# An audio tower on eight cores: a channel-major convolution, attention regrouped around the value product, steps of 1, 1 and 2 rows

## What was changed

- The convolution makes channels the partitions: 3 matmuls of 248 columns for each of rows 0 and 1, and 6 for rows 2 and 3 together. Batch norm is then one ScalarE activation with a scale and a bias for each partition (`conv_out`), and TensorE transposes the result back (`h_T`). The `diag_inv` and `shift` products go.
- Loads: `x` of row 0 comes first, ScalarE's queue loads kernel, identity and row 1, and the parameters by row come as one partition that a matmul spreads.
- Attention multiplies the probabilities with z and projects afterwards (`attend`, `project`); the value products in `keys_values` go. Row halves are separate pieces of work.
- VectorE takes `centre_in`, `residual` and ten of the PSUM drains. GpSimd takes `add_products` 0, 1, 3 and 4, and `add_last` 0 and 1. VectorE keeps `add_products` 2 and 5 and `add_last(2)`.
- Steps are 1, 1 and 2 rows, 14 idle matmuls stand between stages (24 at the start as before), and the order of every engine and bank is new.

```diff
-STEP_ROWS = (1, 2, 1)
+STEP_ROWS = (1, 1, 2)
+GROUPS = ((0,), (1,), (2, 3))
+DIRECT = (3,)
...
-            def conv(b, warm=0):
-                ps = free(f"conv{b}", warm)
+            def conv(g, warm=0):
+
+                ps = free(f"conv{g}", warm)
                 pe.wait_ge(s_kq, 1)
...
+                for k in range(TAPS):
+                    for i, b in enumerate(GROUPS[g]):
+                        last = nc.tensor.matmul(ps[C * i:C * i + C, 0:SEQ], kq[:, k, :], xs[:, b, k:k + SEQ],
+                                                start=(k == 0), stop=(k == TAPS - 1))
+                fills(last, f"conv{g}")
+
+            def h_T(g, warm=0):
...
+                for j in range(NJ):
+                    last = nc.tensor.transpose(ps[0:T, j * PG[g]:(j + 1) * PG[g]], hT[g][:, j, :], id_sb[0:PG[g], 0:PG[g]])
+                fills(last, f"h{g}")
...
+            def attend(b, j, warm=0):
+
+                ps = free(f"az{NJ * b + j}", warm)
+                wait_drained(pe, f"pT{NJ * b + j}")
+                for k in range(NJ):
+                    last = nc.tensor.matmul(ps[C * k:C * k + C, 0:T], zneg[b][:, k, :], pT[b][:, k, j * T:(j + 1) * T],
+                                            start=True, stop=True)
+                fills(last, f"az{NJ * b + j}")
+
+            def project(b, j, warm=0):
+
+                ps = free(f"at{NJ * b + j}", warm)
+                wait_drained(pe, f"az{NJ * b + j}")
+                pe.wait_ge(s_vw, 1)
+                fills(nc.tensor.matmul(ps[0:T, 0:2 * C], az[b][:, j, :], vW[:].rearrange("p i c -> p (i c)"),
+                                       start=True, stop=True), f"at{NJ * b + j}")
...
-            pe.wait_ge(s_part, 16)
-            pe.wait_ge(s_chan, 16)
-            inv_rows(); conv(0, warm=1); shift(0); qkv_weights(warm=1); conv(1); shift(1); attn_weights(warm=3)
...
+            conv(0); row_spread(); qkv_weights(); conv(1); h_T(0); h_T(1, warm=5); attn_weights(); conv(2, warm=1)
+            value_weights(); z_T(0, warm=2); h_T(2); keys(0); scores(0, warm=3); z_T(1); keys(1, warm=3); prob_T(1)
+            z_T(2); prob_T(0); scores(1); attend(0, 1); attend(0, 0); keys(2); project(0, 1); project(0, 0); prob_T(3)
+            z_T(3); scores(2); prob_T(2); attend(1, 1); keys(3); attend(1, 0); prob_T(5); scores(3); project(1, 1)
+            project(1, 0); attend(2, 1); prob_T(4); x_T(0); prob_T(7); project(2, 1); attend(2, 0); w1(4)
+            project(2, 0); prob_T(6); w1(0); gate(0); w2(2); attend(3, 0); attend(3, 1); w1(2); w2(0); x_T(1)
+            comb_T(0); project(3, 1); project(3, 0); gate(1); w1(12); w2(1); x_T(2); w1(10); w1(14); w2(6); comb_T(1)
+            w2(5); x_T(3); w1(6); gate(2); w1(18); w1(19); w2_last(0); w2_last(1); w2(9); comb_T(2); out_all(0)
+            w1(23); w1(20); w1(17); w1(22); w1(16); w1(8); w1(21); w2(8); w2(4); w2(10); w2_last(2); w2_last(3)
+            out_first(3); out_all(1); out_all(2); out_last(3)
...
-            relu(5); variance(LN_FFN, 2); add_attention(3); gate_indices(0); stats(LN_FFN, 3); normalise_ffn(2)
...
+            relu(29); normalise_ffn(3); weigh(2); relu(28); weigh(1); weigh(0); gate_scores(2); gate_largest(2)
+            gate_indices(2); gate_difference(2); relu(37); gate_one_hot(2); relu(39); gate_exp_sum(2); weigh_last(0)
+            gate_p1(2); gate_p2(2); gate_parts(2); weigh_last(1); combine(2); weigh(6); weigh(5); finish_half(0)
+            finish(0); relu(47); relu(41); relu(35); relu(44); relu(32); relu(16); relu(17); relu(43); weigh(9)
+            weigh(8); weigh(4); add_products(2); weigh(10); add_products(5); weigh_last(2); add_last(2); weigh_last(3)
+            finish_half(1); finish_half(2); finish(1); finish(2); finish(3)
```

More of the change, by code:

```diff
@@ L28 @@
 STEP_OF = [s for s in range(STEPS) for _ in ROWS_OF[s]]
+GROUP_OF = [g for b in range(NB) for g in range(len(GROUPS)) if b in GROUPS[g]]
+PG = [C * len(rows) for rows in GROUPS]
 NT = [n * NJ for n in STEP_ROWS]
@@ L38, with nth @@
 HANKEL = SEQ + NJ - 1
-XH = ROWS // NJ
 HANKEL_ROWS = 112
 BANKS = [
[L46 to L54, removed]
-]
+    "conv0 zT0 zT1 pT0 at1 s7 at5 xT1 w1_24 w1_21 y5 w1_34 w1_17 out3".split(),
+    "rows vW s0 s2 s4 xT0 at4 y0 w1_37 cT2 w1_35 w1_42 last3".split(),
+    "qkvT k0_0 k1_1 az0 s5 az2 az5 az4 w1_0 w1_5 gate1_0 y1 w1_36 y9 out2".split(),
+    "conv1 h2 at0 s6 w1_8 gate0_1 az7 at7 w1_20 cT1 w1_12 last0 w1_47 w1_32 y10".split(),
+    "h0 az1 zT3 k3_0 at3 w1_1 cT0 w1_25 w1_29 xT3 gate2_1 w1_38 out0 w1_44 y8".split(),
+    "h1 k1_0 s3 pT3 k3_1 at2 gate0_0 w1_4 gate1_1 xT2 y6 w1_41 w1_16 last2".split(),
+    "kkW k0_1 pT1 k2_0 pT2 pT5 pT7 pT6 az6 at6 w1_28 gate2_0 w1_39 w1_46 w1_45 w1_43 out1".split(),
+    "conv2 s1 zT2 k2_1 az3 pT4 w1_9 y2 w1_13 last1 w1_40 w1_33 y4".split(),
+]
+ORDER = {
[27 rows of a table added]
+}
+def nth(kind, *key):
+    return ORDER[kind].split().index(".".join(str(k) for k in key)) + 1
 def in_bank(step):
@@ L102, in audio_tower @@
         proj_sb = chan[0:C, A_PROJ:A_BN]
-        bn_bias, bn_beta, bn_mean, bn_var = (chan[:, A_BN + i:A_BN + i + 1] for i in range(4))
+        bn_twin = sb("bn_twin", [128, 4])
+        bn_of = [chan[0:C, A_BN:A_ALL], bn_twin[C:2 * C, :]]
+        row_one = sb("row_one", [1, R_ALL])
         rowp = sb("rowp", [128, R_ALL])
@@ L112, in audio_tower @@
         kq = sb("kq", [CIN, TAPS, C], BF16)
[L113 to L120, removed]
+        half = sb("half", [128, 2])
+        ones = sb("ones", [1, 128])
+        bn_v = sb("bn_v", [128, 1])
+        bn_t = sb("bn_t", [128, 1])
+        bn_p = [sb(f"bn_p{h}", [C * (h + 1), 1]) for h in range(2)]
+        bn_s = sb("bn_s", [128, 1])
         ln_add = sb("ln_add", [C, 1])
@@ L137, in audio_tower @@
         x_in = sb("x_in", [CIN, NB, ROWS])
-        xs = sb("xs", [CIN, NB, NJ, XH], BF16)
-        h = [sb(f"h{b}", [T, NJ, C]) for b in range(NB)]
+        xs = sb("xs", [CIN, NB, ROWS], BF16)
+        hT = [sb(f"hT{g}", [PG[g], NJ, T]) for g in range(len(GROUPS))]
         hb = [sb(f"hb{b}", [T, NJ, C]) for b in range(NB)]
@@ L162, in audio_tower @@
         o_sb = [sb(f"o{b}", [T, NJ, C]) for b in range(NB)]
-        o_half = [sb(f"o_half{b}", [T, NJ, C]) for b in range(ROWS_OF[-1][0])]
+        o_half = {b: sb(f"o_half{b}", [T, NJ, C]) for b in range(NB) if b not in DIRECT}
         gt, oh1, oh2, c1, c2, m8 = (
@@ L172, in audio_tower @@
         prod = [sb(f"prod{i}", [128, N[i // PAIRS]]) for i in range(STEPS * PAIRS)]
-        total = [sb(f"total{b}", [128, SEQ]) for b in range(ROWS_OF[-1][0])]
+        total = {b: sb(f"total{b}", [128, SEQ]) for b in range(NB) if b not in DIRECT}
         acc = [sb(f"acc{i}", [128, N[i // 2]]) for i in range(STEPS * 2)]
@@ L190, in audio_tower @@
         s_bnv = sem("bn_variance_ready")
+        s_bnt = sem("bn_offset_ready")
         s_bnp = sem("bn_powers_ready")
-        s_bns = sem("bn_shift_chain")
-        s_diag = sem("bn_diagonals_ready")
-        s_ctr = [[sem(f"ln{i}_centred{b}") for b in range(NB)] for i in range(3)]
+        s_bns = sem("bn_shift_ready")
         s_proj = sem("projection_centred_chain")
@@ L198, in audio_tower @@
         s_lnw = sem("ln_matrix_chain")
-        s_kk = sem("keys_ready")
         s_vw = sem("value_matrix_ready")
[L201 to L205, removed]
+        s_sign = sem("signs_ready")
+        s_st = sem("stats_ready")
+        s_ag = sem("moments_ready")
+        s_cin = sem("input_rows_centred")
+        s_cffn = sem("ffn_rows_centred")
+        s_vin = sem("variance_ready")
+        s_pow = sem("rstd_ready")
+        s_z = [sem(f"z_ready{b}") for b in range(NB)]
         s_xn = sem("xn_ready")
         s_hb = sem("hb_ready")
-        s_z = sem("z_ready")
         s_exp = sem("exp_ready")
@@ L258, in first_layer, with half_rows, h_rows @@
             return f"w1_{2 * (SLOTS * s + slot - k) + e2}", slice(256 * k, 256 * k + N[s])
-        def moment(i, b, j):
-            return mv[i][b][:, j, 0:1], rstd[i][b][:, j:j + 1]
+        def half_rows(j):
+            return slice(C * j, C * j + C)
+        def h_rows(b, j):
+            first = j * PG[GROUP_OF[b]] + C * GROUPS[GROUP_OF[b]].index(b)
+            return product(f"h{GROUP_OF[b]}")[0:T, first:first + C]
         out_rows = out.rearrange("b (p j) d -> b p j d", j=NJ)
@@ L319, in free @@
                 bank, k = USE[name]
-                if k > 1:
-                    pe.wait_ge(drained[bank], k - 1)
+                if k > 1 and BANKS[bank][k - 2][0] == "h":
+                    for b in GROUPS[int(BANKS[bank][k - 2][1:])]:
+                        pe.wait_ge(s_hb, nth("residual", b))
+                        pe.wait_ge(s_cin, nth("centre_in", b))
+                elif k > 1:
+                    pe.wait_ge(drained[bank], drains_until(bank, k - 1))
                 keep_busy(psum[bank], warm)
@@ L370, in shift @@
[L370 to L374, removed]
+                for b in GROUPS[g]:
+                    pe.wait_ge(s_sign, nth("sign", b))
```

(128 more changed lines are left out.)

293 lines of the change are left out of this document (140 added, 153 removed), and 27 rows, old and new, of the table ORDER.

## What the kernel has to compute

```python
# x: (32, 250, 128); everything float32
h = conv1d(sign(x), sign(kernel), 3 taps, VALID) + bias        # (32, 248, 64), sign is +1 or -1
h = (h - moving_mean) * rsqrt(moving_var + 1e-3) + beta
a = layernorm(layernorm(h)) * ln1_g + ln1_b
q, k, v = split(a @ qkv_w + qkv_b)
p = softmax(q @ k.T + rel_bias[m - n]) * scale                 # 248 x 248 in each row of the batch
h = h + layernorm(p @ v @ proj_w + proj_b) * ln2_g + ln2_b
y = layernorm(h)
combine = softmax of the 2 largest of (y @ Wg.T + bg), 0 for the other 6 experts
h = h + sum_e combine[e] * (relu(y @ W1[e].T + b1[e]) @ W2[e].T + b2[e])    # 8 experts, hidden 256
```

## Baseline

| what | value |
|---|---|
| time, median of 3 | 65.45 us |
| the profiled execution | 65.62 us, its span 63.8 us |
| TensorE matmul | 56.3 us busy, 88% |
| VectorE | 46.9 us busy, 74% |
| ScalarE | 31.4 us busy, 49% |
| GpSimd | 12.7 us busy, 20% |
| chain that ended last | PE 59%, DMA 12%, DVE 11%, issue 4% |
| weighing of an expert pair on VectorE | 0.73 us for 496 columns, 0.47 us for 248 |
| ReLU of one hidden tile, 248 columns | VectorE 0.465 us, ScalarE 0.469 us |

### Its profile

The page is one execution under the profiler, slowest core; times in us unless marked ns, Lnnn a source line. Parts: engine busy times, 40 slices in busy tenths (PEclk is TensorE's granted clock), DMA queues, the critical chain, the costliest instruction groups (busy, mean ns, idle before and its releaser), DMA issues.

```text
span 63.8 us, 1459 instructions; the slowest of 8 cores (62.3 to 63.8 us)
## 1 busy us (share of the span) xinstructions
PE 56.3 (88%) x431; PEld 37.4 (59%) x431; DVE 46.9 (74%) x228; ACT 31.4 (49%) x101; POOL 12.7 (20%) x25
## 2 busy tenths in 40 slices
PE   5999999799999989999999999993999999999000
PEld 3768889657688769956545655540563464658000
DVE  0186689949467998999799899962899893999200
ACT  2601363599999894599966577700288000000000
POOL 2030079650012627443100000000000000090000
PEclk9999999999999999999999999999999999999998
DMA  0897777300000000000000022301069966000410
GB/s 0 236 217 142 158 221 180 146 10 10 0 5 0 0 0 0 10 0 0 0 0 5 5 57 79 121 35 47 0 222 212 219 184 150 13 0 0 104 23 3
DMA packets 4269, 4.49 MB, mean 70 GB/s; under 512 B 633, under 2 KB 4134, under 8 KB 4262
## 3 DMA queue, kind: packets, MB, share of 16 engines
q1 hardware_dynamic: 3910, 4.13, 25.2%
q10 hardware_dynamic: 352, 0.27, 1.5%
HBM read 4.11 MB, written 0.29 MB: 69 GB/s over the span
## 4 chain that ended last, share of the span: by engine, by line
PE 59%; DMA 12%; DVE 11%; issue 4%; SPq 3%; ACT 2%; DVEq 0%
PE bank L463 15%; PE bank L314 10%; PE bank L477 10%; DMA cbc<-c_dram 9%; PE bank L419 7%; PE bank L401 4%; DMA c_dram<-cT 3%; SPq L279 3%; PE bank L390 3%; PE bank L408 2%; DVE prod L928 2%; DVE prod L936 2%; PE bank L392 1%; PE bank L367 1%; PE bank L429 1%
## 5 line engine op out<-in xcount | busy, mean ns | idle before, releaser
L463 PE MATMUL bank<-xT,w_sb 64*128 64x248 f32 (+1 forms) x96 | 15.2, 454 | 0.0
L615 ACT ACTIVATE hid<-bank,part 128x248 f32<-128x248 f32 (+1 forms) x26 | 12.7, 533 | 4.6 <-PE bank L463 4.5
L477 PE MATMUL bank<-hid,w_sb 128*64 128x248 f32 (+1 forms) x104 | 14.2, 424 | 0.0
L919 DVE TENSOR_SCALAR hid<-bank,part 128x248 f32<-128x248 f32 (+1 forms) x22 | 11.7, 561 | 0.8 <-PE bank L463 0.6
L641 POOL TENSOR_TENSOR rstd<-vin,half 124x2 f32<-124x2 f32 x12 | 8.4, 706 | 16.5 <-DVE vin L766 8.9
L477 PEld LDWEIGHTS bank<-hid,w_sb 128*64 128x64 f32 x104 | 7.1, 137 | 6.2 <-issue 2.7
L463 PEld LDWEIGHTS bank<-xT,w_sb 64*128 64x128 f32 x96 | 8.6, 186 | 3.3 <-issue 1.0
L314 PE MATMUL bank<-const-bfloat16-1.0 128*128 128x256 bf16 x46 | 9.3, 342 | 0.8 <-PEq L1037 0.8
L314 PEld LDWEIGHTS bank<-const-bfloat16-1.0 128*128 128x128 bf16 x46 | 5.4, 122 | 3.0 <-issue 1.1
L671 POOL TENSOR_TENSOR total<-acc,prod 128x248 f32<-128x248 f32 x2 | 1.5, 739 | 25.4 <-DVE acc L951 25.3
L928 DVE SCALAR_TENSOR_TENSOR prod<-bank,part,cbc 128x248 f32<-128x248 f32 (+1 forms) x9 | 5.0, 558 | 1.3 <-PE bank L477 0.7
(11 more groups left out here) (99 smaller groups left out, 76.7 us busy)
## 6 DMA issues: line engine op xcount, KB each, us to landing
cbc<-c_dram SPq DMA_DIRECT2D x8, 124.0 KB, 3.6
cbc<-c_dram SPq DMA_DIRECT2D x4, 248.0 KB, 5.0
w_sb<-in_w1T SPq DMA_DIRECT2D x4, 128.0 KB, 4.1
w_sb<-in_w2T SPq DMA_DIRECT2D x1, 512.0 KB, 6.2
x_in<-in_x SPq DMA_DIRECT2D x4, 125.0 KB, 3.4
out<-o SPq DMA_DIRECT2D x4, 56.0 KB
part<-in_by_part ACTq DMA_DIRECT2D x1, 206.0 KB, 2.6
rowp<-in_by_row SPq DMA_DIRECT2D x1, 116.5 KB, 4.3
```

The source lines that it names most:

```text
L463: last = nc.tensor.matmul(product(name)[:, cols], w1_sb[half_rows(e2), slot, :], xT[s][half_rows(e2), :], start=True, stop=True)
L477: last = nc.tensor.matmul(ps[C * e2:C * e2 + C, 0:cols.stop - cols.start], w2_sb[:, 2 * pair + e2, k, :], hid[2 * (SLOTS * s + slot) + e2] ...
L615: last = nc.scalar.activation(hid[2 * (SLOTS * s + slot) + e2][:], product(name)[:, cols], ACT.Relu, bias=b1_sb[:, unit:unit + 1])
L919: last = nc.vector.tensor_scalar(hid[2 * (SLOTS * s + slot) + e2][:], product(name)[:, cols], b1_sb[:, unit:unit + 1], 0.0, ALU.add, ALU.max)
```

## Forecast, written ahead of the run

TensorE was taken to bound the kernel from about 12 us to the last second-layer product, VectorE nearly as full in front. 65.45 - 1.8 - 1.1 - 0.4 + 0.7 + 1.3 = 64.2, stated as 64.0 us, range 61.8 to 66.0.

## On the chip

Change in run time: +3.4%.

The changed kernel takes 68.32 us, the median of 10 runs (67.19 to 71.21), against 65.74 us for the kernel before (10 runs, 64.93 to 67.02). The medians lie 2.6 us apart. The ratio is 1.034, 95% interval 1.026 to 1.043, slower by about 2.3 us: ratios leave out the runs in a slower state, with a lower clock on one die or over 1.5% above the kernel's fastest, and medians keep them. The profiled execution took 68.67 us. On its slowest core the TensorE clock was halved for some 10 us, so undisturbed cores are shown beside it.

The account below looks back on a forecast made before the run.

Parts of the forecast that it names:

- TensorE does 1.8 us less.: TensorE, whole stream: dropping shift products (1.2 us), value products (0.9) and eight idle matmuls (0.9), less about 1.2 added, saves 1.8 us.
- the 0.11 us each of the forecast: Idle matmuls on TensorE: about 0.11 us each, so eight fewer give 0.9 us at most.
- The first convolution starts 0.4 us earlier.: Start of the kernel: the first convolution waits for fewer bytes and may gain 0.4 us.
- The 1.1 us gap for the combine weights closes.: TensorE, 40 to 46 us: first-step combine weights are asked for ahead of most expert work, closing the 1.1 us gap.
- The tail costs 1.3 us more.: End of the kernel: with a two-row last step, some 6 us of VectorE work starts with about 2 us of TensorE left; 1.3 us charged.
- The credit for GpSimd's help in the final figure: Final figure: 64.2 us lowered to 64.0, as part of the idle matmuls and of GpSimd's help is uncertain downward.
- VectorE's extra work in the front half costs 0.7 us.: Front half: VectorE takes centring, residual and ten drains, some 4 us of work with little room; 0.7 us charged.
- The strongest way to the other side: Last combine weights land after VectorE's ReLUs run out, and VectorE bounds the front half: 2 us more each, about 67 us.

## Afterwards

### Why the prediction was wrong

Forecast was 64.0 us with 0.66 for faster; measured were 68.32 us against 65.74 us. The main cause: TensorE's stream, from the first keys to the last second-layer product, did not get shorter but 1.5 us longer even where nothing disturbed it (45.81 against 44.33 us, on cores at full clock and without a wait for combine weights), and VectorE's work behind it 0.93 us longer (2.84 against 1.91 us). Waits for combine weights and, on one or two cores, a halved clock add to it, and the slowest of eight cores counts.

- **"TensorE does 1.8 us less."** This is the step that failed. Its terms were the shift products (1.2 us), the value products (0.9), eight fewer idle matmuls (0.9), less 1.2 for what is added, with the regrouped attention as long as the old. The shift products and most of the idle matmuls dropped lay ahead of the first keys, where TensorE waited for VectorE anyway: behind the first keys the idle matmuls went from 8 to 6. That whole part brought the first keys product forward by 0.35 us (median of the cores). The value products did go, 1.29 us, but multiplying the probabilities with z and projecting afterwards takes 5.18 us against 3.94, and the keys, now without value products between them, 1.77 against 1.19. The sum of the three is 6.95 us against 6.42. The expert products, the same in number but in 15 stretches instead of 11, cost 0.5 us more in all, start to start (first layer 14.74 against 14.60 us, second layer 14.39 against 14.02, core 1). The transposes of probabilities, z and x cost 0.5 us more (4.35 against 3.83), and the six idle matmuls, with the short waits that they fill, 1.17 us where eight had taken 0.91 (the 0.11 us each of the forecast). From the first keys product on TensorE's list has 61 stretches of one kind of product instead of 54. That the regrouping and the new order are the reason is argued from the timelines; no run isolates them.
- **"The first convolution starts 0.4 us earlier."** About right: 5.57 against 5.89 us (median of the cores), and that is nearly all of the 0.35 us by which the first keys product came forward.
- **"The 1.1 us gap for the combine weights closes."** It did not. In the old kernel the wait had that length on two cores only (0 to 0.6 us on the others). In the new one TensorE waits 0.3 to 1.4 us on five of the eight cores at a first-layer product whose bank is freed by a weighing that needs the spread weights, and on two others 0.7 us at the transpose of the third step's combine weights. With 28 idle matmuls and the first step's wait taken away the changed kernel took 68.17 us (67.74 us with the wait), as the wait moved to the second step's weights (up to 1.8 us); the two times don't differ by more than the noise. The median stream is 2.2 us longer where the undisturbed one is 1.5 us longer; these waits, and on two cores the clock, are the likeliest source of the remaining 0.7 us.
- **"The tail costs 1.3 us more."** Right in kind, 0.93 us in size, the same on seven of the eight cores (on the core with the halved clock 0.44 us). In a variant that waits for no combine weights the tail stayed 2.84 us, and with the last 496-column weighing and sum cut to 248 columns it was 1.93 us, that of the old kernel. The credit for GpSimd's help in the final figure was wrong: with its late sums put on VectorE the changed kernel took 68.09 us, not told apart from 68.32. VectorE's sum of 248 columns took 1.06 us beside GpSimd's and 0.42 us without it. The Trainium skill, GPSIMD Engine Reference, 1. Specifications, says that GpSimd shares its SBUF interfaces with VectorE and contends with VectorE instructions that have two SBUF inputs. The trace agrees: the weighings, with one input in PSUM, took 0.73 us beside it as without.
- **"VectorE's extra work in the front half costs 0.7 us."** Not tested by itself. The first expert product started 0.9 us earlier than before (24.39 against 25.27 us, median of the cores), but with attention work of two rows still behind it.
- **The clock was missing from the prediction.** With 14 idle matmuls the granted clock fell to 0.50 (1.2 of 2.4 GHz) on one core from about 11.4 to 21.7 us and on a second for about 3.4 us. With 28 it held on all cores up to 30 us and the kernel took 67.74 us, 2.4 us above the kernel before, where 14 gave 2.6 us (ratios to the kernel before 1.037 and 1.034). With none the clock fell on all cores and it took 71.91 us. So the fall at 14 idle matmuls costs about 0.2 us by these medians, which can't be told from noise. The Trainium skill, TensorE: Matmul & The Clock Gate, Part 1, says that the throttled state is the default and activity releases it. The traces agree in kind: without idle matmuls every core fell, with 28 none from 8 to 30 us. With 14 the count of matmuls does not tell which core falls: the two that fell had 24 and 25 matmul records in 8 to 12 us, the six that kept 1.00 had 23 to 26.
- **The strongest way to the other side** was named as late last combine weights together with a front half bound by VectorE, at 67 us. VectorE waited for the last step's weights on no core. It waited for the first step's on all eight (0.4 to 2.1 us) and for the second step's on three (0.4 to 0.9 us). The measured time is beyond that 67 us, but for another reason: the way that came true was the longer stream and tail.

The parts don't add up to the last tenth. VectorE's end came 3.0 us later (median of the cores), the time 2.6 us. The final wait for the stores fell from 2.8 to 3.4 us to 1.3 to 1.4 us, and the time outside the traced span grew from 1.8 us to 2.4 to 2.9 us. Neither is explained, and the two together can hide or add a microsecond: from VectorE's end on the slowest core to the kernel's time it was 6.2 us before, 5.5 us after, and 4.1 us in the old kernel without idle matmuls.

### What to carry to other kernels

Count saved TensorE work only where TensorE is what others wait for: work dropped ahead of the first dependent stage, where it waits for VectorE, bought at most 0.35 us here, and an algebraic regrouping must be priced start to start in the order in which it will run. Give the last step the narrowest tile, since its weighing, summing and adding stand bare behind the last product. With idle matmuls cut, look at the granted clock of every core, not of one: on eight cores the unluckiest sets the time.

### What the runs showed of the hardware

- The same loss of clock cost very different amounts: the old kernel without idle matmuls fell to 0.50 on all 8 cores for 3.4 to 6.9 us and took 65.12 us (before 65.37), the new one without them 71.91 us, where the clock of one core was still low at 30 us. VectorE's last work came 1.0 us later in the old kernel and 2.2 us later in the new one (medians of the cores); in the old one a shorter wait for the final stores made up for it.
- The clock also fell far from the start: in the run with 28 idle matmuls one core waited 1.2 us for combine weights at 39 us, and its granted clock was 0.50 from about 42 to 45 us. That core ended VectorE at 63.94 us, the next slowest at 62.21 us.
- GpSimd's sum of two 496-column tiles took 1.23 us; VectorE's 248-column sum beside it 1.06 us instead of 0.42 us. That sum ended 0.28 us behind GpSimd's, and a 496-column one (1.19 us instead of 0.68 us) 0.53 us behind, as if it got little done before GpSimd was through. Where the two engines' sums overlapped by only 0.1 to 0.2 us, as in the old kernel, VectorE's took 0.40 to 0.42 us.
- All twelve transfers that spread the combine weights, queued early, took up to 21.5 us each, where in place they took 3 to 6 us, and meanwhile TensorE stood still for up to 5.9 us at a time on most cores, while the profile named no engine or transfer that it waited for. Each of these waits ended 1.2 to 1.6 us behind the landing of a 16 KB transfer of instructions; the first such transfer started at 23.3 to 29.5 us in the old kernel treated so and at 13.4 to 15.9 us in the old kernel as it was. Where it started at 23.3 to 24.9 us, TensorE waited at most 0.4 us; where it started at 26.6, 27.2, 28.5 and 29.5 us, the wait was 2.1, 2.4, 3.5 and 5.9 us. A kernel that fills the queues early can stall on its own code.
- The wait for the final stores was 2.6 to 3.5 us in two of the profiled kernels (the one before and its variant without the first wait for combine weights) and 1.3 to 1.4 us in all the others; it is open why.
